# A four-layer graph network on one core: layer 1's statistics taken step by step, first block and opening dealt out anew

### What is the reference?

```python
h = jnp.maximum(_layernorm(x, axis=-1), 0.0)
x = x + _L0_gnn_ref(h, W1, b1, W2, b2, edge_weight, src, dst)      # weighted sum over edges
h = jnp.maximum(_layernorm(x, axis=-1), 0.0)
# layer 1 (all nodes are one graph: batch is zero everywhere)
agg = segment_sum(h[src], dst) / maximum(deg, 1)
f = gelu(agg @ Wl.T + bl + h @ Wr.T, approximate=False)
mean = sum(f) / N_NODES                       # per feature
out = f - mean_scale * mean
var = sum(out * out) / N_NODES                # per feature
x = x + out / sqrt(var + EPS) * gn_weight + gn_bias + h
# layer 2 (mean over cliques, then @ W.T) and layer 3 (gated recurrent unit) follow in the same manner
```

### Which lines change?

It has three parts. In the opening, the row scales of `h0` are computed before the first keys; rows 0 to 12 and 13 to 29 are made by ScalarE and rows 30 to 41 and 42 to 48 by VectorE while the gathers run, none by GpSimd. At the passage, the first block's pieces are loaded as layer 0's last weight sum gives each part of its buffer up; TensorE does the products of 4 pieces first and then flips and mixes among the rest, ScalarE counts pieces before it copies flips, VectorE splits the first cliques in layer 0's tail and takes the first block's `mix` results after all its counts. In layer 1's steps, the loops are written out, rows and sums have two buffers, ScalarE copies the transposed rows, `f` is centred on the mean of step 0 alone, VectorE adds up the first five steps over their blocks so that TensorE needs one product for each instead of seven, the true mean is corrected for at the end, and the products of layer 3's weights stand among the last sums.

```diff
+ACT_ROWS = (13, 30)
+DVE_ROWS = (42, NB)
...
+        r_s, z_s, n_s = (big.view(2 * NPAD - (n + 2) * W, W) for n in range(3))
         sq_all = agg[:, 0:NPAD].rearrange("p (b d) -> p b d", d=D)
...
         reach = hs[:].rearrange("p b d -> p (b d)")[0:DEG_BLOCKS, 4 * P:7 * P].rearrange("p (j c) -> p j c", j=3)
+        hT_pair = (hT_s[:], big.view(NPAD, W))
+        agg_pair = (agg_s[:], big.view(NPAD + W, W))
+        h_pair = (hs[:], edge_area.view(2 * W, W).rearrange("p (b d) -> p b d", d=D))
+        moment = big.view(2 * NPAD - W, W).rearrange("p (n d) -> p n d", d=D)
+        block_sums = ((moment[:, 0, :], moment[:, 1, :]), (moment[:, 2, :], moment[:, 3, :]))
+        centre, mean0, off_mean = (moment[:, n, :] for n in (4, 5, 6))
...
+                for k in range(4):
+                    sp.wait_ge(sem("piece_used"), k + 1)
+                    load_piece(0, 0, k)
                 store_x(NB - 2, 1)
                 load_x_row(NB - 1, 0)
                 store_h(NB - 3, 0)
-
+                for k in range(4, SUBS - 1):
+                    sp.wait_ge(sem("piece_used"), k + 1)
+                    load_piece(0, 0, k)
+                sp.wait_ge(sem("weighed"), NHALF + 2)
+                load_piece(0, 0, SUBS - 1)
                 sp.wait_ge(sem("half_saved0"), 16 * (NHALF // 2 + 1) + 16)
                 sp.wait_ge(sem("half_saved1"), 16 * (NHALF // 2) + 16)
-                sp.wait_ge(sem("agg_done"), 1)
-                load_cliques(0, True)
-                for k in range(SUBS):
-                    load_piece(0, 0, k)
...
-            pool.wait_ge(sem("ln_scaled"), 1)
-            for b in range(ACT_ROWS, NB):
-                nc.gpsimd.tensor_scalar(h0[:, b, :], h0[:, b, :], rstd0[:, b:b + 1], shift0[:, b:b + 1], ALU.mult, ALU.add)
-            pool.drain()
-            nc.gpsimd.tensor_scalar(h0[:, ACT_ROWS:NB, :], h0[:, ACT_ROWS:NB, :], 0.0, None, ALU.max).then_inc(
...
+            def load_rows():
+                for i in range(NS):
+                    if i > 1:
+                        pool.wait_ge(sem("hT"), i - 1)
+                    pool.dma_start(h_pair[i % 2], rows_of(rows_dram, i)).then_inc(sem(f"h_in2{'ab'[i % 2]}"), 16)
+                pool.wait_ge(sem("hT"), NS)
...
-                weigh(NHALF - 1, 0, 0, NB // 2)
+                weigh(NHALF - 1, 0, 0, NB // 2, True)
                 lin1(NB - 2, 1)
-                weigh(NHALF - 1, 0, NB // 2, NB)
+                weigh(NHALF - 1, 0, NB // 2, NB, True)
...
                 row_T(NB - 1, 0)
-                pe.wait_ge(sem("count_taken"), NHALF * SGS + 2)
                 pe.wait_ge(sem("bad_known"), 2)
-                lin1(NB - 1, 0)
-                for j in range(3):
+
+                def reach_sum(j):
                     for t in range(DEG_BLOCKS):
                         n = min(P, TAB - t * P)
                         last = mm(p_reach[j][:, 0:n], pick_row[:, DEG_BLOCKS - 1 - t:2 * DEG_BLOCKS - 1 - t],
                                   tabs[LO + j][:, t * P:t * P + n], start=(t == 0), stop=(t == DEG_BLOCKS - 1))
-                last.then_inc(sem("bad_summed"), 1)
+                    return last
+
+                reach_sum(0)
+                lin1(NB - 1, 0)
+                reach_sum(1)
+                reach_sum(2).then_inc(sem("bad_summed"), 1)
+                pe.wait_ge(sem("count_taken"), NHALF * SGS + 2)
...
+                def multiply_first():
+
+                    pe.wait_ge(sem("taken"), 1)
+                    def block_products(k):
+                        pe.sem_inc(sem("passed"), 1)
+                        pe.wait_ge(sem(f"piece0_{k}"), piece_count(1, 0, 0))
+                        if k == SUBS - 2:
+                            pe.sem_inc(sem("piece_used"), PIECE_CREDIT - (SUBS - 1))
+                        else:
+                            pe.sem_inc(sem("passed"), 1)
+                        pe.wait_ge(sem("planes_ready1"), (k + 1) * SHS)
+                        products(0, k)
+
+                    for k in range(FIRST_PIECES):
+                        block_products(k)
+                    for k in range(SUBS):
+                        flip(k, k, 0, 2)
+                        if k + FIRST_PIECES < SUBS:
+                            block_products(k + FIRST_PIECES)
+                        if k:
+                            mix(k - 1, (k - 1) % 2, 0, 0, 2, used=True)
+
...
+            def rows_T(i):
+                pe.wait_ge(sem(f"h_in2{'ab'[i % 2]}"), i // 2 * 16 + 16)
+                if i > 1:
+                    pe.wait_ge(sem("hT_s"), i - 1)
+                transposes((pA, pD)[i % 2], h_pair[i % 2].rearrange("p b d -> p (b d)")).then_inc(sem("hT"), 1)
...
                 pe.wait_ge(sem("hT_s"), i + 1)
-                pe.wait_ge(sem("biased"), i + 1)
-                product(pB, [(agg_s, wt["WlT"][:]), (hT_s, wt["WrT"][:])]).then_inc(sem("lin2"), 1)
-
-            pe.sem_inc(sem("biased"), 1)
+                if i:
+
+                    pe.wait_ge(sem("biased"), i)
+                product(pB, [(agg_pair[i % 2], wt["WlT"][:]), (hT_pair[i % 2], wt["WrT"][:])]).then_inc(sem("lin2"), 1)
+
+            def sum_block(i, n):
+
+                pe.wait_ge(sem("rows_summed"), 2 * i + n + 2)
+                mm(pC[:, n * TILE:n * TILE + D], ones[:], block_sums[i % 2][n], start=(i == 0), stop=False).then_inc(
+                    sem("sums_made"), 1)
+
+            def sum_rows(i, n):
+
+                pe.wait_ge(sem(("centred", "squared")[n]), i + 1)
+                for b in range(i * SB, (i + 1) * SB):
+                    k = LAST if b == NB - 1 else P
+                    last = mm(pC[:, n * TILE:n * TILE + D], ones[0:k, :], (f_all, sq_all)[n][0:k, b, :], start=False,
+                              stop=(b == NB - 1))
+                last.then_inc(sem("sums_made"), 1)
...
-            rows_T(2, "h_in2", 0)
-
-            def layer_1(i):
-
-                pe.wait_ge(sem("hT_s"), i + 1)
-                rows_T(2, "h_in2", i + 1)
+            rows_T(0)
+            rows_T(1)
+            lin2(0)
+            for i in range(1, NS):
+                if i + 1 < NS:
+                    rows_T(i + 1)
                 lin2(i)
-
-            mean_sums = summed(f_all, "gelu", "sums_made")
-            layer_1(0)
-            layer_1(1)
-            mean_sums(0, first=True)
-            with pe.Fori(2, NS - 1) as i:
-                layer_1(i)
-                mean_sums(i - 1)
-            lin2(NS - 1)
-            mean_sums(NS - 2)
-            mean_sums(NS - 1, last_step=True)
-            square_sums = summed(sq_all, "squared", "sums_made")
-            square_sums(0, first=True)
-            with pe.Fori(1, NS - 1) as i:
-                square_sums(i)
-            square_sums(NS - 1, last_step=True)
-
-
+                if i == 1:
+                    pe.wait_ge(sem("rows_summed"), 1)
+                    mm(pC[:, 0:D], ones[:], block_sums[1][0], start=True, stop=True).then_inc(sem("sums_made"), 1)
+                if i > 2:
+                    sum_block(i - 3, 0)
+                    sum_block(i - 3, 1)
+
+            pe.wait_ge(sem("hT_s"), NS)
             mm(pA[:, 0:D], last_clique[:], wt["WcT"][:], start=True, stop=True).then_inc(sem("fold_made"), 1)
-
+            pe.sem_inc(sem("lin3"), 1)
             nc.tensor.transpose(pD[:, 0:D], wt["Wmsg"][:], ident[:])
             nc.tensor.transpose(pD[:, D:2 * D], wt["WinT"][:], ident[:]).then_inc(sem("fold_made"), 1)
+            sum_rows(NS - 2, 0)
             pe.wait_ge(sem("fold_taken"), 1)
             mm(pD[:, TILE:TILE + 3 * D], flipped_w[:, 0:D], wt["WihT"][:], start=True, stop=True).then_inc(sem("fold_made"), 1)
+            sum_block(NS - 3, 0)
+            sum_rows(NS - 1, 0)
             pe.wait_ge(sem("fold_taken"), 2)
...
             mm(pD[:, 0:3 * D], flipped_w[:, D:2 * D], msg_gates, start=True, stop=True).then_inc(sem("fold_made"), 1)
-            pe.sem_inc(sem("lin3"), 1)
-
+            sum_rows(NS - 2, 1)
+            sum_block(NS - 3, 1)
+            sum_rows(NS - 1, 1)
...
+            act.wait_ge(sem("ln_var"), 1)
+            nc.scalar.activation(rstd0, rstd0, ACT.Sqrt).then_inc(sem("ln_std"), 1)
+            act.wait_ge(sem("ln_scaled"), 1)
+            h0_rows(0, ACT_ROWS[0])
...
-            act.wait_ge(sem("ln_var"), 1)
-            nc.scalar.activation(rstd0, rstd0, ACT.Sqrt).then_inc(sem("ln_std"), 1)
+            h0_rows(*ACT_ROWS).then_inc(sem("h0_ready"), 1)
             high_parts(1, *TILES[1])
...
-                    if rows:
-                        h0_rows(s * ACT_ROWS // SGS, (s + 1) * ACT_ROWS // SGS)
...
+                def count_first():
+                    act.wait_ge(sem("part_added"), 1)
+                    act.sem_inc(sem("passed"), 1)
...
+            def stage_agg(i):
+                if i > 1:
+                    act.wait_ge(sem("lin2"), i - 1)
+                nc.scalar.copy(agg_pair[i % 2], sum1[:, i * W:(i + 1) * W]).then_inc(sem("agg_staged"), 1)
+
+            def copy_rows(i):
```

(178 more changed lines are left out.)

139 lines of the change are left out of this document (67 added, 72 removed).

### Where does the old version spend its time?

The page is one execution under the profiler, slowest core; times in us unless marked ns, Lnnn a source line. Parts: engine busy times, 40 slices in busy tenths (PEclk is TensorE's granted clock), DMA queues, the critical chain, the costliest instruction groups (busy, mean ns, idle before and its releaser), DMA issues.

```text
span 2124.5 us, 62668 instructions
## 1 busy us (share of the span) xinstructions
PE 1960.0 (92%) x22393; PEld 1770.5 (83%) x22393; DVE 1495.2 (70%) x3079; ACT 1213.0 (57%) x3193; POOL 143.0 (7%) x120
## 2 busy tenths in 40 slices
PE   1289999999999999999998999999998878999997
PEld 1279999999999999999998777777887867888854
DVE  8588888888888888888885666666886457000066
ACT  5376666666666666666663888888996643000042
POOL 4700000000000000000000000000000053000021
PEclk7589999999999999999999999999999989999999
DMA  8331222222222222222224333333686169988722
GB/s 234 92 126 71 102 76 101 81 96 87 89 93 83 100 76 102 74 102 74 102 74 142 136 132 131 131 131 131 215 314 223 52 213 356 368 305 301 263 72 75
DMA packets 184485, 304.21 MB, mean 143 GB/s; under 512 B 12641, under 2 KB 135958, under 8 KB 184174
## 3 DMA queue, kind: packets, MB, share of 16 engines
q1 hardware_dynamic: 180506, 290.74, 38.9%
q0 software_dynamic: 3904, 12.50, 1.9%
HBM read 202.70 MB, written 100.48 MB: 143 GB/s over the span
## 4 chain that ended last, share of the span: by engine, by line
PE 82%; ACT 5%; DVE 4%; issue 3%; DMA 3%; POOL 1%; DVEq 1%; ACTq 1%; SPq 0%; POOLq 0%
PE ps L907 26%; PE ps L999 21%; PE ps L896 11%; PE ps L890 7%; PE ps L991 6%; PE ps L977 3%; PE ps L1188 2%; ACT edge_area L1355 1%; PE ps L1066 1%; POOL edge_area L728 1%; PE ps L1163 1%; DMA hs<-node_rows 1%; PE ps L1074 1%; ACT edge_area L1293 1%; ACT big L1361 1%
## 5 line engine op out<-in xcount | busy, mean ns | idle before, releaser
L1355 ACT CAST edge_area<-ps 128x392 f16<-128x392 f32 x784 | 408.1, 520 | 392.9 <-PE ps L890 392.9
L907 PE MATMUL ps<-big,rows_area 128*128 128x128 f32 x4802 | 577.0, 277 | 0.0
L907 PEld LDWEIGHTS ps<-big,rows_area 128*128 128x128 f32 x4802 | 551.9, 192 | 0.0
L896 PE MATMUL ps<-edge_area 128*128 128x98 f16 x6272 | 418.9, 209 | 0.0
L1361 ACT COPY big<-ps 128x392 f32<-128x392 f32 x784 | 418.0, 533 | 0.5 <-PE ps L896 0.3
L1859 DVE TENSOR_TENSOR edge_area<-lo_pair,carry 128x1024 f16<-128x1024 f16 x392 | 276.5, 705 | 133.2 <-PE ps L896 131.9
L896 PEld LDWEIGHTS ps<-edge_area 128*128 128x128 f16 x6272 | 333.2, 98 | 0.0
L890 PE MATMUL ps<-edge_area 128*128 128x98 f16 x3136 | 277.4, 210 | 27.6 <-DVE edge_area L1865 14.3
L999 PE MATMUL ps<-big,agg 128*128 128x256 f16 (+1 forms) x2450 | 278.8, 271 | 0.0
L999 PEld LDWEIGHTS ps<-big,agg 128*128 128x128 f16 x2450 | 232.3, 98 | 25.6
L890 PEld LDWEIGHTS ps<-edge_area 128*128 128x128 f16 x3136 | 190.4, 98 | 44.4 <-DVE edge_area L1865 17.3
(11 more groups left out here) (256 smaller groups left out, 1754.2 us busy)
## 6 DMA issues: line engine op xcount, KB each, us to landing
big<-edge_counts SPq DMA_DIRECT2D x315, 448.0 KB, 5.2
edge_counts<-edge_area SPq DMA_DIRECT2D x49, 1568.0 KB, 5.5
agg<-edge_counts SPq DMA_DIRECT2D x21, 448.0 KB, 6.5
hs<-node_rows POOLq DMA_DIRECT2D x14, 448.0 KB, 4.3
edge_area<-x_stream SPq DMA_DIRECT2D x14, 448.0 KB, 4.0
node_rows<-rows_area SPq DMA_DIRECT2D x1, 3136.0 KB, 13.0
agg_s<-node_rows SPq DMA_DIRECT2D x49, 64.0 KB, 4.8
agg_s<-in_x SPq DMA_DIRECT2D x49, 64.0 KB, 1.8
```

What stands on the lines that cost most here:

```text
L896: last = mm(pair_of(p_weight[s % 4], c), sources_of(slot, r, c), cells_of(oh, slot, r, c), start=(c == 0 and oh is oh_whi), stop=(c == 3 a ...
L907: last = mm(p_sum, h0[:, n, :], w32[:, par, n, :], start=(n == 0), stop=(n == NB - 1))
L1355: nc.scalar.copy(store_slot[:, par, :, cols], p_count[s % 2]).then_inc(sem("count_taken"), 1)
```

### How fast was the old version?

| What | us |
|---|---|
| profiled execution, its own time | 2126.4 |
| its span | 2124.5 |
| PE busy / DVE busy / ACT busy / POOL busy | 1960.0 / 1495.2 / 1213.0 / 143.0 |
| 66 to 96 us (30.00): PE / DVE / ACT / POOL busy | 12.95 / 17.14 / 17.33 / 24.06 |
| 96 to 134 us (38.00): PE / DVE / ACT / POOL busy | 18.85 / 32.80 / 25.23 / 7.97 (one instruction) |
| 1148 to 1172 us (24.00): PE / DVE / ACT busy | 15.19 / 13.60 / 1.91 |
| 1200 to 1600 us (400.00): PE / DVE / ACT busy | 398.68 / 284.56 / 334.27 |
| 1651 to 1685 us (34.00): PE / DVE / ACT busy | 32.24 / 11.44 / 25.40 |
| 1685 to 1705 us (20.00): PE / DVE / ACT busy | 16.31 / 8.89 / 8.89 |

### Did it help?

New time over old: 0.9834, so faster.

The change made the kernel faster: 2092.76 us (median of 4 runs, 2090.55 to 2094.06) against 2127.94 us (4 runs, 2126.1 to 2129.68), a ratio of 0.9834, 95% interval 0.982 to 0.9848. That is 35.2 us by the medians. The two profiled executions lie closer together, 2094.06 and 2126.4 us, and their spans 32.1 us.

What follows compares the result with a forecast made beforehand. TensorE was taken to bound nearly the whole kernel, except the three places changed. Gains of 9 us (opening), 3 us (passage) and 28 us (layer 1) summed to 40 us, giving 2087 us, range 2074 to 2101 us.

Steps and rivals of the forecast that it cites:

- The opening, put at 9 us: Start of the kernel: one-hots at full pace near 97 us, first half ending near 118 us; about 9 us less.
- The passage, put at 3 us: From layer 0 to layer 1: products of four pieces fill TensorE's wait, mixes then queue behind VectorE's counts; 3 us less.
- Layer 1, put at 28 us: Layer 1's steps and end: last product near 1670 us, new rows at about 1687 instead of 1715.65 us; 28 us less.
- The step: Layer 1's steps: each is VectorE's four passes of about 1.1 us, so 4.5 us instead of 5.9 us.
- The load: Start of layer 1's steps: a load of 4.09 us, held there before, is now early.
- The last sums: Behind layer 1's last product: bias, GELU, centring, squares and seven sums, before small operations and GpSimd's passes; no separate size.
- The sentence that everything later moves along: After layer 1's new rows: all later work shifts earlier with the gains, 40 us in sum.
- The strongest way to the other side: Layer 1's steps: doubled sums and table loads make 9 us steps; with longer gather delays about 2132 us; slower 0.03.

### Why the prediction came out near, and which of its terms were mis-sized

The main cause of the outcome: the kernel is 35 us faster because TensorE has 17 us less to do in layer 1's steps and waits less in the opening and at the passage from layer 0. In the traces 13.1 us of the gain lie in the opening, 3.7 at the passage, and 16.5 from the last product of layer 1's sums to its first new rows. In that last stretch TensorE's busy time fell from 63.68 to 46.39 us while its idle time stayed (18.0 and 18.8 us). Column sums make most of the difference, 25.8 us before and 12.1 after: a run of 98 products for the sums of the squares, 12.84 us long, is gone, since VectorE adds up the first five steps over their blocks. In the opening TensorE's idle time up to the first weight product fell by 9.6 us, and the same 383 products took 3.4 us less. With layer 1's steps as before and the rest of the change kept, the kernel took 2113.08 us, 20.3 us more than with the whole change; which of the measures in those steps (second buffers, early centring, VectorE's sums, the order of the last products) is worth how much, no run separated.

The forecast of 2087 us (2074 to 2101) held the measured 2092.76, and its side was right. Its sum of 9, 3 and 28 us, 40 in all, stands against 33.0 us at the first new rows. That it came so near was in part luck, because two errors went against each other.

- **The opening, put at 9 us, gave 13.1.** Both mechanisms were right: GpSimd's rows held up VectorE's one-hots, and ScalarE's rows stood among its first copies. With GpSimd's rows alone moved away the first weight product came 7.0 us earlier, and ScalarE's rows were worth the other 6, by difference. The size failed in two places. The forecast counted from 129.53 us, where TensorE's steady work began, to a first half that ends near 118 us; the first half ended with the first weight product, at 133.25 us before and 120.20 after. And it allowed 3 us for gathers that VectorE's row work might hold up: the last gather began at 77.91 us instead of 77.07. VectorE's operations with two operands from SBUF against GpSimd's is a pairing that Advanced Engine Details and Errata of the Trainium skill names under Miscellaneous Facts, GPSIMD Details, as a conflict over a read and a write interface that the two engines share. This case's trace agrees: VectorE's one-hot took 7.17 us beside an 8.31 us operation of GpSimd, 0.69 us without.
- **The passage, put at 3 us, gave 3.7.** TensorE's wait fell from 6.91 to 3.35 us, and what followed queued behind VectorE's copies, as forecast. No run took it out alone.
- **Layer 1, put at 28 us, gave 16.5 in the trace at its first new rows. This is the term that was mis-sized.** From the last product of layer 1's sums, the forecast gave 34.9 us to the end of the steps' last product and 51.9 us to the new rows; measured were 37.4 and 64.0. So 2.5 us of the miss lie in the steps and 9.7 behind them. Four things are in it.
  - *The step.* "VectorE's four passes of about 1.1 us", a step of 4.5 us, took the sums over blocks for ordinary passes. They take 1.73 and 1.70 us, because they read one element of four bytes and then hop 512 bytes; read in order of address they took 1.08 us. The step was 5.27 us, 3.1 us over in the four steps that VectorE paces. With the sums in order the step was 4.64 us, the stretch 2.9 us shorter and the time 3.7 us less. TensorE's own work is 4.57 us a step, so 4.5 us was out of reach in any case. The Vector Engine (DVE) Microarchitecture Reference of the Trainium skill, under Measured stream behaviour on trn2, has 1.73 ns a column where one source hops 4 KiB at every element and 1.054 where all are contiguous. This case's hop is shorter, and its trace agrees in proportion: 1.73 against 1.08 us for 896 columns.
  - *The load.* The forecast had the load at the start early. It was still waited for, to 1626.9 us, which is 8.3 us after the last product was taken; before it was 7.4. What this cost was not taken apart.
  - *The last sums.* The forecast's bias, GELU, centring, squares and seven sums come, at the durations in the traces (1.09, 0.95, 1.09, 0.95 and 1.73), to 5.8 us, an estimate. The last bias began 0.8 us after the product, behind a sum of VectorE, and from it to the end of the sums passed 11.6 us (1656.79 to 1668.36). TensorE waited for VectorE's sum over blocks to 1661.58 us and then worked without a pause on three groups of seven sums, two single ones and products of layer 3's weights. That is 6.6 us over with the 0.8, the largest part, and it is read from the trace alone.
  - *GpSimd's 4.10 us without work between its first two passes*, a cost that was in no term. The kernel before had 3.46 us of idle time at its own second kind of GpSimd arithmetic in the opening, and 0.84 here. Taking GpSimd's work out of the opening moved that cost behind the gain, onto the path. Every kernel run here that left GpSimd's rows out of the opening shows the 4.10 us in this place, save the one with two small GpSimd operations ahead of the wait, which took it off the path and took 2089.58 us, 3.2 less. What the engine does in the gap is not shown.
- **The sentence that everything later moves along held here, but by the way the steps fell.** Both kernels have three slow sums of VectorE in the last stage, which takes 111.5 and 111.6 us. With the opening alone there were five, and the stage took 117.3 us: the kernel won 13.2 us in the opening and only 6.1 in the time (2121.07 against 2127.2). With GpSimd's output bias left out of that kernel there were none, the stage took 108.5 us, and the time 2112.53. About 0.3 us a step that the slow sums do not explain is open.
- **The strongest way to the other side**, sums twice as long and a table load at each GELU and square, did not come to pass. Sums took 1.6 times a plain pass, and ScalarE loaded one table, of 1.28 us, ahead of its first GELU and none in the steps behind it. The kernel before had loaded two in each of its looped steps, the first at 1649.66 and 1651.91 us; why they went is not shown.

### What carries over to other kernels?

Price a reduction by its access pattern, not by its number of elements, and add up the second engine of a loop, and what waits behind the loop's last step, before you credit the first with the whole gain. When an engine loses its early work, look for start-up costs that it paid there unseen, and for where they will now fall; a dummy operation ahead of its wait can keep them off the path. An early gain shifts the phase of later stages, so read each later stage's length too, above all where GpSimd and VectorE work on SBUF side by side.

### What did the runs show of the hardware?

- Where operations of GpSimd and VectorE that both read two operands from SBUF met in the last stage, the one that started second paid. VectorE's sum of 896 columns took 1.09 us when it started 0.2 us ahead of GpSimd's addition, and GpSimd's then took 2.82 instead of 2.07; when it started 0.02 us behind, it took 3.01 us and GpSimd's 2.08. In the opening a one-hot of VectorE that takes 0.69 us alone took 7.17 us and ended 0.3 us after GpSimd's operation of 8.31 us.
- A reduction of VectorE over 896 single-precision elements took 1.73 us at a hop of 512 bytes for each element and 1.08 us in order of address.
- GpSimd stood still for 4.10 us after its first pass over rows in the kernels whose opening had no arithmetic for it, for 4.77 us before the second of two small operations where these came earlier, and for 3.46 us in the opening where its work stayed there. The cause is not shown.
